# GNN layers on one core: destination one-hots compared against a PSUM row in one instruction a group, and TensorE's table addresses read in two loads of 16 registers a turn

### What is the reference?

```python
def nnconv(x, src, dst, edge_attr, Wn, bn, Wr, b):      # three times, then a like layer with a two-stage edge MLP
    w = relu(edge_attr @ Wn + bn).reshape(E, 16, 16)
    msg = einsum('ei,eio->eo', x[src], w)
    aggr = segment_sum(msg, dst) / max(count(dst), 1)
    return aggr + x @ Wr + b
x = layernorm(x + L0(x)); x = layernorm(x + L1(x))       # L0: three nnconv; L1: one, with batch norm and relu
x = layernorm(x + L2(x))                                 # rows gathered and added
x = layernorm(x + L3(x))                                 # the same, scaled by degrees
```

### Which lines change?

The four compares of a group, each of 128 elements against one column of `dplace`, become one compare of 4 x 128 elements. Its first operand is a row of fp32 numbers that is copied once into a free part of the PSUM bank `H`; its second is `dplace`, broadcast. The tile `calls` is laid out in half turns, and TensorE loads 16 registers ahead of each even group (8 table addresses and 8 accumulator addresses) in place of 32 once a turn.

```diff
-        calls = sb("calls", [1, TURNS, MULTI], i32)
+        calls = sb("calls", [1, TURNS, 2, MULTI // 2], i32)
...
+        iota_p = H[:, BANK // 2:BANK // 2 + P]
...
+            link(V.tensor_copy(iota_p, iota))
...
-            V.tensor_copy(calls[:, :, UN * GT:], homes[:, 0:TURNS * UN * GT].rearrange("a (i k) -> a i k", k=UN * GT))
-            V.tensor_scalar(calls[:, 0:IT, 0:UN * GT],
-                            sources[:, PAD:PAD + NT].rearrange("a (i k) -> a i k", k=UN * GT),
+            V.tensor_copy(calls[:, :, :, 2 * GT:],
+                          homes[:, 0:TURNS * UN * GT].rearrange("a (i h k) -> a i h k", h=2, k=2 * GT))
+            V.tensor_scalar(calls[:, 0:IT, :, 0:2 * GT],
+                            sources[:, PAD:PAD + NT].rearrange("a (i h k) -> a i h k", h=2, k=2 * GT),
                             PIECES * F, None, ALU.mult).then_inc(s_calls, 1)
...
-                for q in range(GT):
-                    last = V.tensor_scalar(ohd[:, k, q, :], iota_i[:, 0:P],
-                                           dplace[:, bass.ds((UN * t.i + u) * GT + q, 1)], None, ALU.is_equal)
-                last.then_inc(s_oh, 1)
+                tiles = bass.ds((UN * t.i + u) * GT, GT)
+                V.tensor_tensor(ohd[:, k, :, :], iota_p.unsqueeze(1).to_broadcast([P, GT, P]),
+                                dplace[:, tiles].unsqueeze(2).to_broadcast([P, GT, P]), ALU.is_equal).then_inc(s_oh, 1)
...
-                    return addresses([T48[:, bass.ds(source[GT * u + q] + F * c, F)]
+                    return addresses([T48[:, bass.ds(source[q] + F * c, F)]
...
-                    if u == 0:
+                    if u % 2 == 0:
                         regs[0] = nc.values_load_multi_w_load_instructions(
-                            calls[0:1, bass.ds(t.i, 1), :].rearrange("a i k -> a (i k)"), engines=[mybir.EngineType.PE],
+                            calls[0:1, bass.ds(t.i, 1), u // 2, :].rearrange("a i k -> a (i k)"), engines=[mybir.EngineType.PE],
...
-                        sources_in(ph, *behind(t, u, 0), regs[0][0:UN * GT])
+                        k = GT * (u % 2)
+                        sources_in(ph, *behind(t, u, 0), regs[0][k:k + GT])
...
-                        k = UN * GT + GT * u
+                        k = 2 * GT + GT * (u % 2)
```

### What does the profiler show before the change?

How to read it: one execution, slowest core, us unless ns; L and a number is a source line. 1 busy time by engine, 2 the same in 40 slices (tenths; PEclk the granted TensorE clock), 3 DMA queues, 4 the chain that set the end, 5 groups by cost and what they waited for, 6 DMA issues and landing times.

```text
span 4632.6 us, 113089 instructions
## 1 busy us (share of the span) xinstructions
PE 2769.7 (60%) x27289; PEld 2136.8 (46%) x27290; DVE 3156.3 (68%) x6571; ACT 1926.7 (42%) x4779; POOL 2886.5 (62%) x2678
## 2 busy tenths in 40 slices
PE   0488888888235555554566666666555452565555
PEld 0366666666224344343455544555333331554443
DVE  9433333333169999999778777777777774777887
ACT  0233333333124444444466656666322221443443
POOL 0677777777325555555699988999799993000000
PEclk9999999999655555555566666666555555666666
DMA  1233333333545454455455544555599991332222
GB/s 27 97 127 127 127 129 127 128 127 126 58 93 141 143 140 142 141 142 141 134 159 160 163 140 146 159 158 159 173 316 318 316 313 31 80 78 68 77 77 61
DMA packets 716266, 644.99 MB, mean 139 GB/s; under 512 B 284447, under 2 KB 610972, under 8 KB 716189
## 3 DMA queue, kind: packets, MB, share of 16 engines
q1 hardware_dynamic: 676188, 515.08, 39.0%
q0 software_dynamic: 40000, 128.96, 7.7%
HBM read 433.65 MB, written 209.93 MB: 139 GB/s over the span
## 4 chain that ended last, share of the span: by engine, by line
issue 26%; POOL 20%; PE 16%; DVE 15%; DMA 9%; ACT 4%; DVEq 2%; SPq 2%; ACTq 1%; POOLq 1%
POOL work L545 12%; POOL rec_d L585 7%; PE acc L1263 4%; DVE ohd L979 4%; DVE H L988 3%; PE acc L1388 3%; PE W L1381 3%; DMA rowbuf<-dplace_d 3%; PE TX L1332 2%; DMA rec_d<-work,stage 2%; DMA rowbuf<-key_d 2%; DMA work<-rec_d 1%; ACT work L660 1%; DVE work L1018 1%; DVE early L1085 1%
## 5 line engine op out<-in xcount | busy, mean ns | idle before, releaser
L545 POOL TENSOR_TENSOR work<-work,xg 128x512 f32<-128x512 f32 x1632 | 2017.3, 1275 | 604.9 <-ACT work L660 571.5
L988 DVE TENSOR_REDUCE H<-work 128x64 f32<-128x1024 f32 x816 | 999.5, 1225 | 279.1 <-POOL work L545 265.7
L1332 PE MATMUL TX<-T,early 128*128 x9792 | 479.5, 177 | 768.1 <-issue 386.3
L585 POOL DMA_INDIRECT rec_d<-work,stage x782 | 761.3, 973 | 210.3 <-issue 195.0
L1332 PEld LDWEIGHTS TX<-T,early 128*128 128x128 bf16 x9792 | 407.7, 108 | 909.0 <-issue 488.7
L660 ACT ACTIVATE work<-W 128x512 f32<-128x512 f32 x1224 | 668.3, 606 | 28.9 <-PE W L1381 25.9
L1388 PE MATMUL acc<-work,ohd 128*128 128x147 bf16 x3264 | 527.8, 312 | 138.0 <-DVE work L1018 123.5
L1381 PE MATMUL W<-wstack,early 99*128 99x256 bf16 x2448 | 588.7, 389 | 6.2 <-ACT work L660 4.0
L1388 PEld LDWEIGHTS acc<-work,ohd 128*128 128x128 bf16 x3264 | 372.7, 137 | 246.9 <-issue 178.9
L1263 PE MATMUL acc<-w2s,early 128*128 128x256 f32 x1568 | 410.3, 408 | 10.5 <-DVE work L881 3.9
L979 DVE TENSOR_SCALAR ohd<-iota_i,dplace 128x128 bf16<-128x128 int16 x816 | 402.1, 553 | 0.0
(11 more groups left out here) (229 smaller groups left out, 3906.1 us busy)
## 6 DMA issues: line engine op xcount, KB each, us to landing
early<-gathers_d SPq DMA_DIRECT2D x408, 256.0 KB, 2.8
work<-rec_d SPq DMA_DIRECT2D x204, 512.0 KB, 4.7
ohd<-ohd_d SPq DMA_DIRECT2D x612, 128.0 KB, 2.6
gathers_d<-early SPq DMA_DIRECT2D x204, 256.0 KB, 3.5
rowbuf<-place_d SPq DMA_DIRECT2D x204, 128.0 KB, 3.4
ohd_d<-ohd SPq DMA_DIRECT2D x204, 128.0 KB, 2.3
early<-gathers_d SPq DMA_DIRECT2D x204, 128.0 KB, 4.4
rowbuf<-dplace_d SPq DMA_DIRECT2D x204, 128.0 KB, 2.9
```

Of the source, the lines that this page charges most:

```text
L545: return eng.tensor_tensor(w, w, xi, ALU.mult)
L585: pool.indirect_dma_start(rec_d, bass.IndirectOffsetOnAxis(stage[0:m, r, k:k + 1], 0), rec32[0:m, r, k, :], None).then_inc(s_sc[r], 16)
L988: V.tensor_reduce(msg[:, u, :, :], wr[:, u, :, :].rearrange("p q (o i) -> p q o i", o=F), AX, ALU.add)\
L1332: last = T.matmul(x_out()[:, F * q:F * q + F], rows, tables[PIECES * q + c], start=(c == 0), stop=(c == PIECES - 1), skip_group_check=True)
```

### How fast was the old version?

| what | value |
|---|---|
| median of 3 runs | 4633.94 us |
| profiled execution, its own time | 4634.46 us |
| its span | 4632.6 us |
| granted TensorE clock over the span | 0.687 |
| busy, of the span: PE, DVE, ACT, POOL | 60%, 68%, 42%, 62% |
| 1300 to 1900 us (phase 0): PE, DVE, ACT, POOL busy | 299.76, 532.41, 272.65, 321.27 us of 600 |
| the same stretch: granted clock, DMA share | 0.56, 0.49 |
| 2600 to 3250 us (phases 1 and 2): PE, DVE, ACT, POOL busy | 433.75, 505.80, 418.73, 624.03 us of 650 |
| 3250 to 3700 us (phase 3): DMA share | 0.88 |
| stores of the destination one-hots (phase 0) | 204, first issued at 1348.6 us, last at 2243.6 us |

### What was expected?

VectorE was taken to bound phase 0, GpSimd phases 1 and 2, and transfers to fill phase 3. Gains of 257 us in phase 0 and 8 us in phases 1 and 2 gave 4634 - 265 = 4369 us; predicted 4370, between 4310 and 4445.

### What happened to the run time?

The kernel now needs 6.4% less time.

The kernel takes 4339.23 us (median of 4 runs, 4325.21 to 4347.69), against 4633.11 us before in the same series. The ratio is 0.9363, with a 95% interval from 0.9338 to 0.9389. The profiled execution took 4347.69 us, its span is 4345.9 us. 4370 was forecast, between 4310 and 4445.

What follows compares the result with a forecast made beforehand.

Steps and rivals of the forecast that it cites:

- VectorE limits phase 0: Phase 0: VectorE is the limit, busy 532 of 600 us, and TensorE and GpSimd wait for it.
- The new compare takes 0.69 us in place of 2.02: Phase 0: one 512-element compare, one operand in PSUM, takes 0.69 us a group; the four old ones took 2.02 us.
- VectorE is thus relieved of 1.33 us a group: Phase 0: the new compare saves VectorE 1.33 us a group; a group falls from 4.41 to 3.1 us.
- Two loads of 16 cost TensorE about what one of 32 did, in shorter stops: TensorE's register loads: about the same cost in shorter stops; 8 us added for phases 1 and 2.
- TensorE's own floor of 2.6 us a group: Phase 0: TensorE without waits starts a group each 2.1 us; register loads add 2.13 us a turn, making 2.6 us.
- the 1.26 us that the forecast took: Phase 0: gain a group with 3.15 us taken, as three engines near 3 us disturb one another; 257 us over 204 groups.
- Phases 1 and 2 return a few us, 8 us taken: Phases 1 and 2, limited by GpSimd: shorter load stops may return a few of its 26 idle us in 650.
- The way to a slower time: Compare waits for GpSimd, 2.8 us; each load costs 2.1 us; group 5.2 us, total 4795 us; slower by over 0.2%: 0.04.

### Why was the prediction right in its total and wrong in its split?

The forecast was 4370 us, a gain of 257 us from the compare in phase 0 and 8 us from the register loads in the other phases. The measured time is 4339.23 us, a gain of 294 us, inside the range. The cause of the gain is that VectorE, which sets the pace of phase 0, loses less time in two ways: its compares of the one-hots wait less for GpSimd's multiplications (2.35 us a group for all of them before, 1.24 after), and TensorE's stop for its address registers no longer makes it run dry (idle 0.39 us a group before, 0.12 after). A group of phase 0 fell from 4.41 to 3.07 us, which is 272 of the 287 us between the two traces.

**VectorE limits phase 0: right.** With four compares from a row in PSUM in place of one, and the loads of 16, VectorE was busy 0.62 us a group longer and the group was 0.61 us longer, while GpSimd's multiplications stayed at 1.29 us. After the change VectorE is still busy 481 of 500 us.

**The new compare takes 0.69 us in place of 2.02: right.** It took 0.68 us. The old ones were long because they waited for GpSimd. The prediction said this of them with only a group's mean in hand, which cannot show it; the runs do. The same 128-element compare took 241 to 252 ns near the end of the kernel, where GpSimd is idle, and up to 1350 ns in phase 0. From a row in PSUM four compares of that length took 332 to 344 ns each, all 816 of them. And one compare of 512 elements with its row in SBUF had a mean of 907 ns and a longest of 1794 ns, where the one with the row in PSUM never took more than 684. This agrees with the Trainium skill, "GPSIMD Engine Reference", section "1. Specifications", which lists contention of GpSimd with VectorE instructions "in a 2-port perf mode or with two SBUF inputs"; the compare with its row in PSUM has one SBUF input, and did not wait. Its 680 ns are near the 691 ns that the Trainium skill gives for an fp32 `tensor_tensor` add of 512 elements ("VectorE: DVE Perf Modes", the section on the TRN2 errata).

**"VectorE is thus relieved of 1.33 us a group": wrong, 1.11 us.** The wait did not vanish whole. The compare that builds the source one-hot stands next in VectorE's order, reads SBUF, and had come through at 0.34 us behind four compares that had done the waiting. It now takes 0.56 us: before, none of its instructions started during a multiplication (0 of 112 in 500 us), after the change 71 of 162 did. VectorE's busy time fell from 4.08 to 2.97 us a group. Its place behind the compares is not the whole reason. With the old compares and only the loads changed, this one-hot took 0.60 us, so what also counts is when GpSimd's multiplications fall.

**"Two loads of 16 cost TensorE about what one of 32 did, in shorter stops", with 8 us for that: the sum was right, the worth was wrong.** The loads take 2 x 1.107 us in place of 2.137 us a turn over the whole kernel; in phase 0 both are longer, 2.51 us for one of 32 and 1.18 for one of 16 (medians). But the forecast counted the stop only as a part of TensorE's own floor of 2.6 us a group, well under the limit, and so gave it nothing in phase 0. With the loads alone changed the kernel took 4496.4 us, 142 us less than before; with the compare alone it took 4414.78 us, 224 us less. The two overlap: on top of the compare the loads are worth some 70 us (0.9517 to 0.9363 of the time before), of which about 50 us lie in phase 0 (3.31 to 3.07 us a group) and the rest mostly in phases 1 to 3. With both loads of 16 put one behind the other at the head of the turn the kernel took 4672.27 us, so it is the breaking up of the stop, not the smaller load.

Two things happen on VectorE when the stop is broken up. With the loads alone changed its waits for ScalarE once a turn, 30.3 us in 28 turns before, were gone (0.27 us a group), and its two kinds of compare, whose code was the same, took 1.97 us a group in place of 2.35. With both loads at the head of the turn the 28 waits were back, 40.3 us. So the stop makes the waits. That it does so through ScalarE, which works in order, and that it also bunches GpSimd's multiplications so that the compares wait longer, is read from the timeline of before and not shown by a run of its own.

**The two errors nearly cancelled.** The compare was worth 1.10 us a group by itself, not the 1.26 us that the forecast took (3.15 us a group against 3.31 measured); the loads brought 0.24 us more. That the total came within 31 us of the forecast is in part luck.

**Phases 1 and 2 return a few us, 8 us taken: right, but they were not alone.** They returned 5.5 us. Phase 3, to which the forecast gave nothing because it is full of transfers, returned 7.1 us more. With the compare alone phases 1 to 3 gave nothing, so this part belongs to the loads.

**The way to a slower time did not come about.** It had the new compare wait for GpSimd and take 2.8 us (its longest is 684 ns), and each load of 16 cost the whole 2.1 us (median 1.107 us, longest 1.565 us). Its 5.2 us a group were the old 4.41 and the dearer compare; the loads added nothing there either.

### What carries over to other kernels?

When an instruction has waited for a shared resource, the one behind it in the same engine's order may have had a free pass; forecast that it takes over a part of the wait (here 0.34 to 0.56 us), and count the gain from the busy time of the engine. A stop of an engine that is far from its own limit is not free where in-order engines carry it to the one that is at its limit: look for a wait that comes once per stop (here 28 in 28 turns), and break the stop into pieces. Here loads of 16 registers were short enough, and loads of 8 brought nothing more (4502.84 us against 4496.40, each without the new compare).

Where two changes act on the same limit, run each alone before crediting either. Here they gained 224 and 142 us alone and 294 us together.

### What did the runs show of the hardware that was not expected?

- A register load of TensorE's sequencer from SBUF took 592, 1107 and 2137 ns for 8, 16 and 32 registers (medians of whole kernels): 64 ns for each register and about 80 ns beside. In phase 0 the 28 loads of 32 between 1400 and 1900 us took 2301 to 2709 ns; the cause is open. Two loads of 16 in a row were worse than one of 32: 4672.27 us against 4637.61.
- Waits between VectorE and GpSimd run both ways: with the one compare of 512 elements reading both operands from SBUF, GpSimd's multiplications rose from 1296 to 1420 ns.
- The chain of waits of the kernel after, 1500 to 1800 us, consists of GpSimd's multiplications (53.8%) and issue (43.9%), while 0.62 us more of VectorE's time made the group 0.61 us longer. With two engines this close (412 and 481 us busy of 500) the chain names one of them, and only a change to one of them tells.
